# Attention inside a fused kernel: weighted sums in two column halves, and a constant fill moved from GpSimd to ScalarE

## The diff under test

Two edits. First, `heads_fill` runs on ScalarE behind the last activation of the first expert stage, and no longer on GpSimd between scatters and gathers. It writes 32-bit words: `qs` and `ks` are allocated as fp32 words and viewed as bf16; the word for 1, 1 is the new constant `m.pair`, set once by GpSimd at the program's start. ScalarE waits for the last second layer (`f.second`) and the scatters. Second, `weighted_sums` is called twice a slot, with 256 columns each: the first half behind S2 as before, the second behind S3. The first half of the first key tile opens the accumulation for the bank.

```diff
@@ sorted_scalar
+    if f.fill:
+        act.wait_ge(f.second, f.base.second + len(f.groups))
+        for p, part in enumerate(f.parts):
+            act.wait_ge(f.scattered[p], f.base.scattered[p] + 16 * part.lanes)
+        heads_fill(act, m, f.fill)
@@ sorted_pool
-    if f.fill:
-        for p, part in enumerate(f.parts):
-            pool.wait_ge(f.scattered[p], f.base.scattered[p] + 16 * part.lanes)
-        heads_fill(pool, s, f.fill)
@@
-    pool.memset(f.qs[64:P, :, :, :], 0.0).then_inc(f.stack_cleared, 1)
-    pool.wait_ge(f.stack_cleared, 1)
-    pool.memset(f.ks[64:P, :, :, :], 1.0).then_inc(f.stack_cleared, 1)
-    pool.wait_ge(f.stack_cleared, 2)
+    wide = [HALF_ROWS, f.qs_words.shape[1]]
+    act.activation(f.qs_words[P - HALF_ROWS:P, :], m.zeros[P - HALF_ROWS:P, 0:1].to_broadcast(wide), ACT.Copy).then_inc(f.stack_cleared, 1)
+    act.activation(f.ks_words[P - HALF_ROWS:P, :], m.pair[P - HALF_ROWS:P, 0:1].to_broadcast(wide), ACT.Copy).then_inc(f.stack_cleared, 1)
@@ weighted_sums
+        own = slice(part * (S // 2), (part + 1) * (S // 2))
         for j in range(4):
-            last = pe.matmul(m.bank[1][32 * j:32 * j + 32, :], f.v[:, h, tile, 4 * group + j, :], f.p[:, slot % 2, j, :],
-                             start=tile == 0, stop=tile == 3)
-        last.then_inc(f.summed, 1)
+            last = pe.matmul(m.bank[1][32 * j:32 * j + 32, own], f.v[:, h, tile, 4 * group + j, :], f.p[:, slot % 2, j, own],
+                             start=tile == 0 and part == 0, stop=tile == 3 and part == 1)
+        if part:
+            last.then_inc(f.summed, 1)
@@ body of heads_tensor
-                if former and slot and tile == 2:
-                    weighted_sums(former, slot - 1)
+                if former and slot and tile >= 2:
+                    weighted_sums(former, slot - 1, tile - 2)
...
-            weighted_sums(former, SLOTS - 1)
+            weighted_sums(former, SLOTS - 1, 0)
+            weighted_sums(former, SLOTS - 1, 1)
```

More of the change, by code:

```diff
@@ L713 @@
 NHEADS, HD = 16, 8
+HALF_ROWS = P // 2
+ONE_PAIR = float.fromhex("0x1.007f00p+0")
 HALF_HEADS = NHEADS // 2
@@ L734, in score_place, with heads_fill @@
     return n + 2 if slot >= TAKE_QK and with_qk else n
-def heads_fill(pool, s, f):
-    pool.memset(f.qs[64:P, :, :, :], 0.0).then_inc(f.stack_cleared, 1)
-    pool.wait_ge(f.stack_cleared, 1)
-    pool.memset(f.ks[64:P, :, :, :], 1.0).then_inc(f.stack_cleared, 1)
-    pool.wait_ge(f.stack_cleared, 2)
+def heads_fill(act, m, f):
+    wide = [HALF_ROWS, f.qs_words.shape[1]]
+    act.activation(f.qs_words[P - HALF_ROWS:P, :], m.zeros[P - HALF_ROWS:P, 0:1].to_broadcast(wide), ACT.Copy).then_inc(f.stack_cleared, 1)
+    act.activation(f.ks_words[P - HALF_ROWS:P, :], m.pair[P - HALF_ROWS:P, 0:1].to_broadcast(wide), ACT.Copy).then_inc(f.stack_cleared, 1)
 def heads_tensor(pe, nc, m, s, f, stage):
@@ L780, in shifted_scores, with weighted_sums @@
         last.then_inc(f.scored, 1)
-    def weighted_sums(b, slot):
+    def weighted_sums(b, slot, part):
         group, tile, h = slot // 4, slot % 4, b[1] % 2
-        if tile == 0:
-            pe.wait_ge(f.out_kept, count(b, 4, group + 1))
-        pe.wait_ge(f.exps, count(b, 2 * SLOTS, 2 * slot + 2 + 2))
+        if part == 0:
+            if tile == 0:
+                pe.wait_ge(f.out_kept, count(b, 4, group + 1))
+            pe.wait_ge(f.exps, count(b, 2 * SLOTS, 2 * slot + 2 + 2))
+        own = slice(part * (S // 2), (part + 1) * (S // 2))
         for j in range(4):
-            last = pe.matmul(m.bank[1][32 * j:32 * j + 32, :], f.v[:, h, tile, 4 * group + j, :], f.p[:, slot % 2, j, :],
-                             start=tile == 0, stop=tile == 3)
-        last.then_inc(f.summed, 1)
+            last = pe.matmul(m.bank[1][32 * j:32 * j + 32, own], f.v[:, h, tile, 4 * group + j, :], f.p[:, slot % 2, j, own],
+                             start=tile == 0 and part == 0, stop=tile == 3 and part == 1)
+        if part:
+            last.then_inc(f.summed, 1)
     def turn_maxima(b, half):
@@ L1693, in heads_buffers @@
     tmp("h_gap", [P, HEADS_GAP])
-    f.qs, f.ks = (tmp(n, [P, 2, NHEADS, S], BF16) for n in ("qs", "ks"))
+    f.qs_words, f.ks_words = (tmp(n, [P, NHEADS * S])[:, :] for n in ("qs", "ks"))
+    f.qs, f.ks = (words.bitcast(BF16).rearrange("p (b h s) -> p b h s", b=2, h=NHEADS) for words in (f.qs_words, f.ks_words))
 def build(nc, a, out, stages):
@@ L1720, in build @@
         m.order = sb("order", [P, TILES * 8])
-        m.ones, m.zeros = sb("ones", [P, P]), sb("zeros", [P, P])
+        m.ones, m.zeros, m.pair = sb("ones", [P, P]), sb("zeros", [P, P]), sb("pair", [P, 1])
         sizes = {batches * TILES * top for top in PARTS for batches in PARTS[top]}
@@ L1989, in _ @@
             pool.memset(m.zeros[:, :], 0.0)
+            pool.memset(m.pair[:, :], ONE_PAIR)
             pool.memset(m.xt[:, :, 0:1], 0.0).then_inc(s.filled, 1)
```

## What the kernel has to compute

```python
def _L0_attn_b_ref(x, Wq, Wk, Wv):            # 16 heads of 8 features
    q = (x @ Wq.T).reshape(N, S, H, hd).transpose(0, 2, 1, 3)
    ...                                        # k and v alike
    energy = jnp.einsum('nhqd,nhkd->nhqk', q, k)
    attn = jax.nn.softmax(energy / jnp.sqrt(jnp.float32(hd)), axis=3)
    out = jnp.einsum('nhql,nhld->nhqd', attn, v)
```

## Baseline

| | |
|---|---|
| three runs | 2332.12, 2341.05, 2341.81 us (median 2341.05) |
| the profiled execution | 2335.51 us, span 2333.7 us, mean granted PE clock 0.824 of full speed |
| busy PE, DVE, ACT, POOL | 71%, 73%, 44%, 46% of the span |
| first expert stage, from its first token transposes to the barrier | from about 170 to 358 us |
| attention stage | from 358 to about 918 us |

### One profiled run, no edit

The page is one execution under the profiler, slowest core; times in us unless marked ns, Lnnn a source line. Parts: engine busy times, 40 slices in busy tenths (PEclk is TensorE's granted clock), DMA queues, the critical chain, the costliest instruction groups (busy, mean ns, idle before and its releaser), DMA issues. The chain is left out here.

```text
span 2333.7 us, 29519 instructions
## 1 busy us (share of the span) xinstructions
PE 1662.1 (71%) x8402; PEld 980.2 (42%) x8402; DVE 1701.3 (73%) x3318; ACT 1026.5 (44%) x1753; POOL 1079.1 (46%) x846
## 2 busy tenths in 40 slices
PE   5636654888888897693553890688878988985592
PEld 2325651222222222692333790334434443443592
DVE  7975644877777783554776663599999999997664
ACT  3433430255555556361880460444344434431261
POOL 5636451211111100633313774366666666574766
PEclk8656785799999998696785795879888987997696
DMA  8012123333222310223000451000000000000253
GB/s 241 1 10 72 39 67 43 41 44 42 36 37 36 39 22 2 64 84 89 1 0 24 125 157 60 0 0 1 1 1 0 0 1 0 0 0 7 94 169 105
DMA packets 141579, 102.34 MB, mean 44 GB/s; under 512 B 16360, under 2 KB 133360, under 8 KB 141328
## 3 DMA queue, kind: packets, MB, share of 16 engines
q1 hardware_dynamic: 129168, 75.72, 15.4%
q0 software_dynamic: 12288, 25.19, 3.7%
HBM read 42.92 MB, written 38.27 MB: 35 GB/s over the span
## 5 line engine op out<-in xcount | busy, mean ns | idle before, releaser
L1511 POOL TENSOR_TENSOR m_hc<-m_state,bc 128x512 f32<-128x512 f32 x256 | 378.2, 1478 | 215.7 <-DVE m_state L1454 215.7
L921 DVE TENSOR_REDUCE maxima<-banks 128x1 f32<-128x512 f32 x512 | 330.4, 686 | 89.6 <-PE banks L770 83.8
L1454 DVE TENSOR_TENSOR_SCAN m_state<-banks,m_drive 128x512 f32<-128x512 f32 x256 | 310.0, 1211 | 22.2 <-ACT banks L1381 20.4
L1381 ACT ACTIVATE banks<-banks,rates 128x512 f32<-128x512 f32 x256 | 168.7, 661 | 341.8 <-PE banks L1227 341.1
L879 ACT ACTIVATE h_p<-banks 128x1024 f32<-128x1024 f32 x256 | 250.0, 1023 | 140.5 <-PE banks L778 139.9
L522 POOL DMA_INDIRECT yg<-sorted_y,index x192 | 196.7, 1025 | 167.5 <-DMA sorted_y<-ys 101.6
L323 ACT ACTIVATE hid<-banks,slot 128x128 f32<-128x128 f32 x708 | 211.2, 367 | 132.7 <-PE banks L279 132.7
L770 PE MATMUL banks<-ks,qs 128*128 128x512 bf16 x512 | 201.6, 411 | 78.1 <-DVE maxima L921 44.5
L279 PE MATMUL banks<-xt,slot 128*128 128x128 f32 x1416 | 213.0, 286 | 33.0 <-issue 22.3
L511 POOL DMA_INDIRECT sorted_x<-xn,index x192 | 193.6, 1008 | 89.9 <-issue 56.7
L279 PEld LDWEIGHTS banks<-xt,slot 128*128 128x128 f32 x1416 | 185.6, 199 | 41.9 <-issue 37.5
(11 more groups left out here) (252 smaller groups left out, 3073.1 us busy)
## 6 DMA issues: line engine op xcount, KB each, us to landing
xg<-sorted_x SPq DMA_DIRECT2D x58, 256.0 KB
sorted_y<-ys SPq DMA_DIRECT2D x58, 256.0 KB
qs<-part SPq DMA_DIRECT2D x144, 64.0 KB
ks<-part SPq DMA_DIRECT2D x144, 64.0 KB
sorted_x<-zeros SPq DMA_DIRECT2D x3, 1984.0 KB, 15.9
t1w<-in_t1w SPq DMA_DIRECT2D x16, 256.0 KB, 6.2
sorted_x<-xn,index POOLq DMA_INDIRECT x192, 2.2
yg<-sorted_y,index POOLq DMA_INDIRECT x192
```

The costliest lines, as they stand in the source:

```text
L921: dve.reduce_max(f.maxima[:, tile, head:head + 1], m.bank[bank][:, :], AX_X).then_inc(f.ring_read, 1)
L1381: act.activation(m.bank[2 + n % 2][:, :], m.bank[2 + n % 2][:, :], ACT.Exp, scale=f.rates[:, col:col + 1]).then_inc(f.decays, 1)
L1454: dve.tensor_tensor_scan(f.state[:, n % 4, :], m.bank[2 + n % 2][:, :], f.drive[:, n % 4, :], 0.0, ALU.mult, ALU.add).then_inc(f.states, 1)
L1511: pool.tensor_tensor(f.hc[:, n % 8, :], f.state[:, n % 4, :], f.bc[:, now[1] % 2, 1, :], ALU.mult).then_inc(f.weighed, 1)
```

## A guess before measuring

No engine bounds the whole span: PE and VectorE are about equally busy and change places by stage. 2335.5 - 26.2 (fill off GpSimd) - 5.6 (halves), with ScalarE's fills hidden, gave 2304 us, range 2284 to 2320.

## Timing with the edit

Faster: a run takes 1.0% less time than it did.

| | before | after |
|---|---|---|
| median of the runs that were compared | 2340.89 us | 2315.01 us (2307.17 to 2319.81) |
| the profiled execution, and its span | 2335.51, 2333.7 us | 2319.81, 2318.0 us |
| memset at the attention stage's start | 358.25 us | 331.12 us |
| last `h_o` of the attention stage | 917.40 us | 896.21 us |

The changed kernel takes 0.9899 of the time before, 95% interval 0.9882 to 0.9917: by the ratio 24 us less (19 to 28). The prediction was 2304 us, faster, with a range from 2284 to 2320. Time and sign are inside it; what fell out of it is one of its two terms. The attention stage was to get 5.6 us shorter and is 5.9 us longer (917.40 - 358.25 = 559.15 before, 896.21 - 331.12 = 565.09 after).

The account below looks back on a forecast made before the run.

Parts of the forecast that it names:

- Fill taken off GpSimd: First expert stage: VectorE's weight copies are no longer stretched beside GpSimd's fills; 26.2 us come back, bounds 23.7 to 28.0.
- Fill put on ScalarE: End of first expert stage: two fills of 6.9 us each, hidden before the barrier; cost nothing, without cover 13.8 us.
- W in halves: Attention stage: splitting `weighted_sums` around a slot's last score tile makes a round 0.80 us shorter, 5.6 us in seven.
- d: Price added per attention slot by entering and leaving the four narrow column groups twice: 0.24 us, bounds 0 and 0.35.
- PE-bound: Attention intervals in which PE never waits, 3.27 us, seven of 16 a round: each loses d, to take 3.5 us.
- VectorE-bound: Attention intervals waiting for VectorE's `add_sums`, 4.57 us, six of 16 a round: each gains 0.43 us, to 4.1.
- in seven rounds -5.6 us: Attention stage: a round's 16 intervals sum to 12 d - 3.68, which is -0.80 us, taken over seven rounds.
- rival 2: Attention slots: the price d is higher, 0.3 up to 0.6, but the fill's gain stays; 2309 to 2334 us; chance 0.13.
- rival 1: Attention slots: narrow halves cost hardly more than their columns, d under 0.1; 2283 to 2291 us; chance 0.10.
- rival 3: Attention slots: a half lasts as long as a whole, d 1.10, +67 us in seven rounds; 2376 us; chance 0.04.
- rival 4: First expert stage: the stall is only half returned, the copies meeting something else such as loads; about 2317 us; chance 0.06.
- rival 5: End of first expert stage: ScalarE's fills outlast their 28.1 us cover; 2314 us at 38 us of fills; chance 0.05.

Follow-up runs that it names:

- e1: The changed kernel with only the fill on ScalarE, `weighted_sums` whole as before; 2310.86 us, 0.9895 of the kernel before.
- e3: The changed kernel with PE's ten attention rounds written out instead of looped, other engines keeping their loops; 2309.19 us, 0.9883 of the kernel before.
- e2: The kernel before with only `weighted_sums` in halves, the fill still on GpSimd; 2339.35 us, 1.0017 of the kernel before.
- e5: Fill on ScalarE, no halves, 256 idle instructions added to PE's loop; 2333.51 us, 0.9990 of the kernel before.
- e6: The changed kernel with `weighted_sums` halved for only five slots, 160 more loop instructions than whole; 2299.63 us, 0.9833 of the kernel before.
- e7: Fill on ScalarE, `weighted_sums` whole but earlier in five slots where PE waits for VectorE; 2292.01 us, 0.9819 of the kernel before.

## Review

### Why the prediction was right, and which step of it failed

- **Fill taken off GpSimd, -26.2 us: right.** The barrier came 27.1 us earlier, and e1 gained 24 us (21 to 28). The Trainium skill, in SBUF — State Buffer (Who interferes with whom), says that a copy in a two-port mode and a GpSimd instruction exclude each other for a whole instruction; this case agrees: copies of 13.32 and 14.19 us beside the memsets, 0.75 to 1.00 without.
- **Fill put on ScalarE, 6.9 us each, hidden: right.** 7.03 and 7.01 us.
- **W in halves, the price d = 0.24: right, a little low.** Half to S3 0.57 (0.55 said), PE-bound 3.50 and 3.56 (3.5), VectorE-bound 4.13 (4.1), VectorE's idle time 0.20 (0.2). A round without a jump got 0.57 us shorter by e3, where the sum said 0.80: seven rounds are -4.0 instead of -5.6. The difference lies in the PE-bound intervals: timed by VectorE's reads of S3's tile, the seven of a round grew by 0.23 to 0.34, 0.28 in the mean. Taken back from 12 d - 3.68 = -0.57, d is 0.26.
- **The sum "in seven rounds -5.6 us": wrong, by its sign.** The step counted a round as sixteen slots and an end, costed the 128 further matmuls in the loop by their time on PE alone, and multiplied by seven. Nothing in it asked what a longer list costs where the loop jumps back. That costs 9.5 us (e3), which turns -4.0 into about +5.5; the stage measured +5.9, and e2 as a whole +4.0 (1.6 to 6.3).
- **The rivals.** The time lies above the forecast's own 2291 to 2309 and in that of rival 2, a price of 0.3 and more (2309 to 2334), but not by its mechanism: d stayed at 0.26, and e2 and e3 put the loss at the jumps. Rivals 1, 3, 4 and 5 fall with the slot rows, the chunk spacing and the fills' 7 us.

That the code's size is the cause is shown by e5 (size without halves: wait) and e6 (halves without size: no wait), that the jump is the place by e3. The Trainium skill, in Runtime: NRT & Kernel Launch (Instruction fetch mechanics), says that a taken branch whose target is not in the current window of two pages has to wait for a DMA fetch of the target page, and that the memory is refilled in blocks of 16 KiB. The runs agree on the fetch, with packets of 16 KB and waits of 3.2 to 4.5 us. The section gives TensorE 128 KiB, eight such blocks, but also calls the memory two blocks wide. The runs do not agree with a width of two: two rounds of PE's code take 6 or 7 packets when they are straight (e3), and the loop of before brought in 6 in its first pass and none in the other two, so more than two stayed. Why the wait has this length stays open.

The median lies 11 us above the point. 5.4 are the kernel before itself, whose median beside these runs was 2340.89 and not 2335.5; 9.5 are the jumps and 1.6 the slots. The remaining -5.5 (0.9 of it the barrier, 27.1 us earlier and not 26.2) is no larger than the runs scatter (2307 to 2320).

That the time lies inside the range all the same is luck as far as the halves go: their term missed the stage by 11.5 us (-5.6 said, +5.9 measured), and the range went 16 us above the point for other reasons (the bounds of the fill, rival 2, the median). The sign comes from the fill alone.

### What to carry to other kernels

When an edit adds instructions to a hardware loop, read the packets of the instruction queue (q8 here) in a later pass before costing the edit by its slots: if there are none, the loop stays with the engine, and an edit can end that. Then count what the edit adds to the loop; if it does not fit, either write the loop out (e3) or move work without adding any (e7). And split or move only where the other engine is late: eight halves won more than sixteen, and five whole W's moved into PE's idle time won more than any halves.

### What was not expected of the hardware

- A loop on PE that is 256 or 512 instructions longer than that of before (counted as above) fetches 7 to 10 packets of 16 KB in the second and third pass and stands 3.2 to 4.5 us at each jump; with 160 more it fetches nothing there.
- The wait costs more than its length: behind 3.85 us of idle PE the granted clock was 0.51 from 545 to 550 us, where the kernel before, at the same place of its loop (565 to 575 us), had 1.00.
- The same instructions vary by stage: seven Mamba rounds, untouched by any of these kernels, took 529.0 us in the profile before, 531.2 after, 523.9 in e1 and 530.6 in e3. Of the 5.5 us that the profile of after lost behind the attention stage, 2.3 lie there; the cause was not looked for.
